# The exponent's bias taken from the first of eight sorted values instead of from a reduction over them

### Which function is being tuned?

```python
# per token and head, shapes in brackets
sx8, sy8 = top_k(sx, 8), top_k(sy, 8)              # [8], [8], sorted, largest first
pairs    = sx8[:, None] + sy8[None, :]             # [64]
best     = top_k(pairs, 8)                         # [8], sorted, largest first
gate     = softmax(best)                           # exp(best - best[0]) / sum(...)
out     += sum over the 8 experts e: gate[e] * gelu(xn @ down[e]) * up[e]
```

### What does the change do?

The bias of the 8 heads, `-best[0]`, was a maximum with negation over all eight best values of each head (8 results from 64 elements per partition). Now the first, which is the largest, is multiplied by -1 (8 results from 8 elements, read with a stride of 8). The instruction stays on VectorE, in its place, with the same semaphore.

```diff
             def bests(t, s):
                 for h in range(H):
                     last = nc.vector.max(best[:, s, h, :], pairs[:, h, :])
                 last.then_inc(bested, 1)
                 dve.drain()
-                nc.vector.tensor_reduce(bias[:, s, :], best[:, s, :, :], X, ALU.max, negate=True).then_inc(biased, 1)
+                nc.vector.tensor_scalar(bias[:, s, :], best[:, s, :, 0:1].rearrange("p h a -> p (h a)"), -1.0, None,
+                                        ALU.mult).then_inc(biased, 1)
```

### Where does the old version spend its time?

How to read it: one execution, slowest core, us unless ns; L and a number is a source line. 1 busy time by engine, 2 the same in 40 slices (tenths; PEclk the granted TensorE clock), 3 DMA queues, 4 the chain that set the end, 5 groups by cost and what they waited for, 6 DMA issues and landing times. The chain is left out here.

```text
span 3629.9 us, 108450 instructions
## 1 busy us (share of the span) xinstructions
PE 3268.1 (90%) x40814; PEld 2730.2 (75%) x40816; DVE 2528.6 (70%) x7254; ACT 1815.8 (50%) x4530; POOL 1241.1 (34%) x1823
## 2 busy tenths in 40 slices
PE   5887899999989999897899999999999999774866
PEld 4776899999967777545788998898999898643345
DVE  6784899999968888657455655555655555478765
ACT  3331787877757777574433333333333333224463
POOL 4562888888833333303300000000000000155032
PEclk8996999999999999898799999999999999877677
DMA  4001000000022222200365554555555555264000
GB/s 122 1 0 38 1 0 0 0 0 0 1 64 79 78 78 79 57 1 7 87 129 132 132 130 122 139 128 133 131 131 123 138 127 133 67 113 71 0 3 26
DMA packets 375492, 254.10 MB, mean 70 GB/s; under 512 B 118676, under 2 KB 371560, under 8 KB 374536
## 3 DMA queue, kind: packets, MB, share of 16 engines
q1 hardware_dynamic: 370824, 245.44, 28.0%
q10 hardware_dynamic: 4352, 4.20, 0.5%
HBM read 233.53 MB, written 15.75 MB: 69 GB/s over the span
## 5 line engine op out<-in xcount | busy, mean ns | idle before, releaser
L2462 PE MATMUL psum<-L_xattn_ctxT,L_xattn_q_ctx 128*128 128x257 f32 x2048 | 511.2, 390 | 2.1 <-DMA L_xattn_ctx<-ctx_dram 2.1
L1061 PE MATMUL psum<-L_ffn_share,L_ffn_prob 128*128 128x128 f32 x4096 | 487.9, 278 | 23.2 <-DVE L_ffn_prob L994 15.2
L878 POOL TENSOR_TENSOR L_ffn_sums<-L_ffn_sims 128x1024 f32<-128x1024 f32 x256 | 485.0, 1911 | 61.4 <-DVE L_ffn_prob L994 61.4
L2493 PEld LDWEIGHTS psum<-L_xattn_probT,L_xattn_ctx 32*128 32x128 f32 x16384 | 468.9, 187 | 44.6 <-issue 42.0
L1061 PEld LDWEIGHTS psum<-L_ffn_share,L_ffn_prob 128*128 128x128 f32 x4096 | 471.3, 193 | 35.9 <-DVE L_ffn_prob L994 25.7
L2493 PE MATMUL psum<-L_xattn_probT,L_xattn_ctx 32*128 32x128 f32 x16384 | 493.2, 273 | 2.1 <-DVE L_xattn_probT L2376 2.1
L2314 ACT ACTIVATE L_xattn_prob<-psum,L_xattn_nmax 128x258 f32<-128x258 f32 x512 | 238.8, 471 | 478.7 <-DVE L_xattn_nmax L2362 462.0
L2285 POOL TENSOR_TENSOR L_xattn_z_var<-L_xattn_z_mv,L_xattn_z_eps 128x1 f32<-128x1 f32 x32 | 6.1, 190 | 1248.4 <-DVE L_xattn_z_mv L2388 1219.1
L2462 PEld LDWEIGHTS psum<-L_xattn_ctxT,L_xattn_q_ctx 128*128 128x128 f32 x2048 | 369.0, 191 | 64.3 <-issue 5.5
L920 ACT ACTIVATE psum<-L_ffn_sums,L_ffn_bias 128x512 f32<-128x512 f32 x512 | 339.1, 686 | 63.6 <-DVE L_ffn_prob L994 58.7
L994 DVE SCALAR_TENSOR_TENSOR L_ffn_prob<-L_ffn_sums,L_ffn_best,psum 128x512 f32<-128x512 f32 x512 | 358.4, 742 | 6.9 <-ACT psum L920 3.8
(11 more groups left out here) (459 smaller groups left out, 6567.2 us busy)
## 6 DMA issues: line engine op xcount, KB each, us to landing
L_xattn_ctx<-ctx_dram SPq DMA_DIRECT2D x512, 256.0 KB, 3.9
L_xattn_ctxT<-ctx_T_dram SPq DMA_DIRECT2D x128, 257.0 KB, 3.2
L_xattn_k_all<-ctx_T_dram SPq DMA_DIRECT2D x128, 128.5 KB, 2.1
L_xattn_v_all<-ctx_dram SPq DMA_DIRECT2D x128, 128.0 KB, 2.2
L_attn_qkv_scratch<-L_attn_qkv SPq DMA_DIRECT2D x24, 256.0 KB, 2.8
L_attn_rows<-L_attn_qkv_scratch SPq DMA_DIRECT2D x24, 256.0 KB, 5.3
start_raw<-ctx_dram ACTq DMA_DIRECT2D x16, 256.0 KB, 11.8
L_xattn_v_rows<-L_xattn_v SPq DMA_DIRECT2D x8, 256.0 KB, 2.3
```

The costliest lines, as they stand in the source:

```text
L878: nc.gpsimd.tensor_tensor(sums[:, h % RING, :, :], sx, sy, ALU.add).then_inc(summed, 1)
L1061: last = nc.tensor.matmul(pair(2 * s)[:, c * P:(c + 1) * P], prob[:, h % RING, c * P:(c + 1) * P], share[:, h % RING, :], start=(h == 0 an ...
L2462: last = nc.tensor.matmul(scores(s)[:, g, 0:CTX], q_ctx[:, p, c, b, h:h + 4, :].rearrange("p h n -> p (h n)"), ctxT[:, b, c, :], start=(c ...
L2493: last = nc.tensor.matmul(mix_bank(r)[:, c * P:(c + 1) * P], ctx[rows, b, k, c * P:(c + 1) * P], probT[rows, b % 2, k, :, :].rearrange("p ...
```

### How fast was the old version?

| | |
|---|---|
| median of 3 runs | 3633.45 us (3631.84 to 3634.82) |
| profiled execution: its time, its span | 3631.84 us, 3629.9 us |
| expert stage, its exponentials | 368.6 to 1001 us, 32 phases |
| busy of 100 us, from 500 to 600 us | PE 97.70, PEld 93.18, DVE 93.56, ACT 79.64, POOL 86.96 |
| granted clock there | 1.00 |
| whole span | PE 90%, DVE 70%, ACT 50%, POOL 34% |

### What was predicted before the run?

In the expert stage VectorE (93 to 94% busy) and TensorE (98%) were taken to hand the lead to each other within a tile. The sum was 3633.45 - 0.3 = 3633.1 us, range 3629.5 to 3637.0.

### What happened to the run time?

Run time went up by 0.67%.

The changed kernel takes 3659.26 us (median of 4, 3658.09 to 3660.41) against 3634.14 us (median of 4, 3631.84 to 3638.57). The ratio is 1.0067, 95% interval 1.0050 to 1.0085: slower by 25 us. The forecast was no change.

What follows compares the result with a forecast made beforehand.

Steps and rivals of the forecast that it cites:

- The duration of the new instruction: Product-key expert stage, VectorE, once per tile: the replacement of the 0.22 us reduction should take 0.16 to 0.20 us.
- The saving that was reasoned from the element count: Reading 8 elements per partition instead of 64 saves VectorE about 0.04 us per tile, at most 0.06.
- The reciprocal as evidence: A 128x8 reciprocal taking 203 ns beside a running GpSimd sum was held to speak against the slower-kernel case.
- The rival for a slower kernel: New instruction and GpSimd's sum hinder each other in SBUF: 0.95 us less 0.65 slack, 32 tiles, 10 us, 3643 us; slower 0.04.
- That VectorE has slack before the softmax totals: VectorE idles 0.65 us before the totals, in a chain not waiting for the changed instruction; 14.4 us over 22 tiles.
- That a gain of 0.04 us per tile would be absorbed: Of at most 1.3 us over 32 tiles, most lengthens VectorE's wait before the totals; a quarter, 0.3 us, leaks through.

### Why was the prediction wrong, and which of its steps held?

The main cause of the 25 us: the new instruction, a VectorE tensor_scalar with input and output in SBUF, did not finish before the GpSimd sum that was running beside it. It comes up where GpSimd runs three sums of 1.91 us back to back, just as the third starts. So it took 1917 ns in the median instead of the 220 ns of the reduction that it replaced, and in all 32 tiles it ended 25 to 29 ns after GpSimd's running instruction. Reading the same 8 strided elements with a reduction took 167 ns and brought the kernel back to 3634.71 us, ratio 1.0001 (0.9991 to 1.0011). With two SBUF inputs instead of a constant the wait was the same (1916 ns, 3659.52 us). With GpSimd's sums cut in halves of 1.05 us, where it came up 0.65 us into a half, it fell to 428 ns. So it is the operation and what is left of GpSimd's instruction that count, not the data.

What is held, the traces don't say. The Trainium skill (SBUF — State Buffer, Who interferes with whom) names it: VectorE's second pair of SBUF ports is GpSimd's only one and is an exclusive lock for a whole instruction, tensor_scalar can enter a mode that takes it, an instruction with two SBUF inputs contends with a GpSimd instruction that reads SBUF, and `tensor_reduce` never contends on this chip. Beside the sums this case's runs agree in all three: 1917, 1916 and 167 ns in the same place.

They do not bear out the lock for every GpSimd instruction. Late in the kernel before, GpSimd raises 8 numbers per partition to a power (L142). The same kind of tensor_scalar, 128x128 from SBUF to SBUF (L160), ran eight times in a row there, started every 0.26 us, and none lasted over 347 ns, though five of them lay wholly inside the 1.64 us of that power:

```profile
3499.19 2.12 DVE L160 TENSOR_SCALAR L_attn_front_xn_sb<-x_sb,L_attn_front_mv_sb,L_attn_front_rstd_sb 128x128 f32<-128x128 f32 x8
...
3499.70 1.64 POOL L142 TENSOR_TENSOR L_attn_front_rstd_sb<-L_attn_front_var_sb,minus_half 128x8 f32<-128x8 f32 x1
```

So the wait is shown beside GpSimd's sums, differences and products (0.29 to 1.91 us), and it is absent beside this power. Here the measurement decides against a lock for the whole of every GpSimd instruction; why the power differs, no run shows.

Point by point:

- **The duration of the new instruction (0.16 to 0.20 us expected): this step failed.** It measured 1917 ns. It was taken from a tensor_scalar of 128x32 (182 ns) that ran once, in another stage, with no GpSimd instruction beside it, and from a reciprocal of 128x8 (203 ns) beside a running sum. Neither has both things that matter, the operation and a GpSimd sum under way. The saving that was reasoned from the element count is real, 53 ns for 64 elements cut to 8, but only in an operation that does not wait.
- **The reciprocal as evidence that the new instruction and GpSimd's sum do not hinder each other: failed too.** That it took 203 ns beside a running sum showed that a reciprocal is free of it. It said nothing of a tensor_scalar.
- **The rival for a slower kernel had the mechanism and the wrong size and chance.** It let the new instruction and GpSimd's sum hinder each other, with a wait of half a sum, 0.95 us, less 0.65 us of VectorE's idle time, 10 us in all, 3643 us; a slower kernel was given a chance of 0.04. The instruction lasted a whole sum: 1917 ns against 1912 ns for the mean sum. An average over random arrival does not apply where both engines are timed by the same event, here the end of VectorE's MAX8 for the top values: it releases GpSimd's pair sums, which the three sums follow at once, and VectorE runs on without a gap up to the bias. In both kernels the bias instruction comes up 10 to 27 ns after the third sum starts (before, for one: 507.37 us against 503.61 + 2 x 1.87 = 507.35), from the third tile to the last, which for this operation is the worst phase there is.
- **That VectorE has slack before the softmax totals: right, and it was spent.** VectorE idled 0.65 us per tile there, because the chain that it waits for (GpSimd's sums and differences, then ScalarE's exponential) does not depend on the bias. Over the stage that idle time fell from 22.0 to 1.4 us. In one tile, from the start of the best values (L961) to VectorE's next products (L994, after the change L995) is 1.40 us before and 3.04 us after, +1.64. From the same start to the totals it is 3.65 us before and 4.55 us after, +0.90: the slack took back 0.74 us. The distance between two steady tiles grew from 19.89 to 20.77 us, +0.88. From the third tile to the last, 29 distances, the bias instruction's start moved from 407.5 to 984.5 us before and from 409.5 to 1011.4 us after: 601.9 - 577.0 = 24.9 us, as much as the kernel lost, 25.1 us between the medians. (The two profiled executions lie further apart, 3629.9 and 3659.1 us of span; the other 4 us are outside these tiles, 2 of them before the stage.) The first two tiles lost nothing that counts: the instruction took 0.30 and 1.16 us there, and the slack in the second was 2.04 us.
- **That a gain of 0.04 us per tile would be absorbed: right.** The kernel with the 167 ns reduction saves 0.053 us x 32 = 1.7 us of VectorE's time and does not differ from before.

The trace of the kernel before had a sign of it. In the attention stages the same operation, at L160, at times runs beside GpSimd's products. The view of that line, kernel before (shortest, median, longest ns):

```profile
L160 DVE TENSOR_SCALAR L_attn_front_xn_sb<-x_sb,L_attn_front_mv_sb,L_attn_front_rstd_sb x128: 253/343/1052, 89.3 to 3514.1; 128x128 f32<-128x128 f32 x80, 128x128 f32 x48
```

The longest, 1052 ns, is four times the shortest. It started 0.07 us after a product of GpSimd of 1.04 us and ended at 3223.14, just after that product's end at 3223.06:

```profile
3222.02 1.04 POOL L2653 TENSOR_TENSOR L_attn_k<-L_attn_rows,L_attn_head 128x512 f32<-128x512 f32 x1
3222.09 1.05 DVE L160 TENSOR_SCALAR L_attn_front_xn_sb<-x_sb,L_attn_front_mv_sb,L_attn_front_rstd_sb 128x128 f32<-128x128 f32 x1 [0.49 <-POOL L_attn_front_rstd_sb L142]
```

One that came up in the middle of such a product, in an earlier stage:

```profile
97.07 1.04 POOL L616 TENSOR_TENSOR L_attn_q<-L_attn_qk,const 128x512 f32<-128x512 f32 x1 [5.83 <-DVE L_attn_qk L690]
```

```profile
97.55 0.64 DVE L160 TENSOR_SCALAR L_attn_front_xn_sb<-x_sb,L_attn_front_mv_sb,L_attn_front_rstd_sb 128x128 f32<-128x128 f32 x1
```

It starts 0.48 us after GpSimd's product began, takes 0.64 us where most of its stage take 0.25 us, and ends at 98.19, just after the product's end at 98.11. The median of the line, 343 ns, hides it. A median or a mean of a group tells the usual case; here only the longest told that there is something to wait for. Not every spread is a wait: the step from 253 to 343 ns appears where no GpSimd instruction runs.

What is left open: how long the tensor_scalar would take by itself in this place (no instance ran without a GpSimd instruction beside it; the shortest, 0.30 us, had one of 0.29 us), what it would cost if it were issued where GpSimd waits for VectorE, and why GpSimd's power did not hold a tensor_scalar up. None of these was tried.

### What carries over to other kernels?

- Before a VectorE instruction is swapped for a "cheaper" one beside a busy GpSimd, ask which kind it is. Here reductions, MAX8, the reciprocal and instructions with one of their tensors in PSUM kept one length beside GpSimd, to within 25 ns in a group of one shape; a tensor_scalar from SBUF to SBUF and an instruction with two SBUF inputs waited for the end of GpSimd's running sum or product, however little they had to do.
- Price such a wait by the length of GpSimd's instruction and by the phase at which VectorE arrives, read from the timeline, and not by an average; then subtract the slack that stands behind it.
- Look at the shortest and the longest duration of the same operation in other stages. Of a spread from 253 to 1052 ns at one shape, the long end was a wait in disguise. The timeline tells whether it ends with GpSimd's instruction.

### What did the runs show of the hardware that was not expected?

- The wait is recorded as the instruction's own busy time: VectorE went from 93.56 to 96.80 us busy of 100 (500 to 600 us) while it did less work. No view of waits names it; the clue is a duration out of proportion to the shape.
- A GpSimd sum of two broadcast operands, back to back, costs 1.87 us for 1024 elements per partition and 1.005 us for 512, from start to start: two halves are 0.14 us dearer, which over 256 sums is 0.14 x 256 = 36 us of GpSimd's time and became 16 us of the kernel's (3652.18 against 3636.11 us).
